# Output weights scaled in place of gates, norms and copies moved between engines, in a two-layer attention, recurrence and mixture kernel

### What does this kernel compute?

```python
x = x + neighbourhood_attention(ln(x))            # 8 heads, 7x7 window
t = t + experts0(ln(t))                           # 8 experts, top 2, hidden 256, relu
# third block, on y = ln(x):
input_state = silu(y @ Wi + bi)                   # pairs: real, imaginary
gate = silu(y @ Wg + bg)
lam = sigmoid(y @ Wl + bl)
gr, gi = lam * cos(theta), lam * sin(theta)
ir, ii = (1 - lam) * inp2[..., 0], (1 - lam) * inp2[..., 1]
hr1, hi1 = complex_scan(ir, ii, gr, gi)           # over rows, and again over columns
hr, hi = hr1 + t(hr2), hi1 + t(hi2)
feat = concatenate([hr, hi])
feat = (feat - mu) * rsqrt(var + 1e-5) * ln_g + ln_b
x = x + feat * gate @ Wo + bo
t = t + experts1(ln(t))                           # 8 experts, top 2, hidden 512, gelu
```

### What was edited?

- The gates of the third block are no longer multiplied by the gain and the bias of the feature norm. GpSimd multiplies the output weights by them instead, into two new tiles, during the attention. ScalarE makes the gates before it copies the scanned state.
- In the third block VectorE finishes the real state before it adds the parts of the imaginary one, and turned features go to banks 5 and 7.
- All rows of a norm are normalised by VectorE; before, ScalarE did two of the four from the second norm on. For the third and fourth norm the next activation table is loaded ahead of the copies of the turned rows.
- In the attention, all exponentials come before the copies of weight units 2 and 3; units 4 and 5 get their high part from a converting DMA instead. The last sum of values stands ahead of both projections, and VectorE scales all four tiles before it adds the residuals. The rotation tables are made in pieces between the maxima.
- The low part of the third block's weights moves into the first mixture. The output of expert 6 (of 0 to 7) is weighed in two halves.
- At the start, the column table is loaded ahead of the identity, small products of zeros stand around the first turned rows, and mask products are made later for two of the four banks.

```diff
--- before.py
+++ after.py
@@ -66,7 +66,7 @@
 UNITS = 12
-CAST_FROM = 6
+CAST_FROM = 4
 QUADRANT = 32
@@ -167,7 +167,7 @@
         gate_d = sb("gate_d", [P, TILES, EXPERTS])
-        minus_mean = sb("minus_mean", [P, TILES])
+        wo_gain, wo_bias = sb("wo_gain", [P, 2, P]), sb("wo_bias", [P, 2, P])
         weight_b = sb("weight_b", [P, 2, TOKENS])
...
@@ -292,8 +291,8 @@
                 sp.dma_start(x_tok[:, :, :], x.rearrange("(n p) c -> p n c", p=P)).then_inc(ld_x, 16)
+                sp.dma_start(col[:, :], cols).then_inc(ld_cols, 16)
                 sp.dma_start(ident[:, :], identity).then_inc(ld_id, 16)
-                sp.dma_start(col[:, :], cols).then_inc(ld_cols, 16)
                 sp.dma_start(attn_raw[:, :], attn_w).then_inc(ld_attn, 16)
@@ -352,12 +351,17 @@
                 pool.wait_ge(split_hi, 1)
-                nc.gpsimd.tensor_tensor(gate_w[:, :, 1, :], gate_raw, gate_w[:, :, 0, :].bitcast(F32), ALU.subtract)
-                for u in range(4):
+                nc.gpsimd.tensor_tensor(gate_w[:, :, 1, :], gate_raw, gate_w[:, :, 0, :].bitcast(F32),
+                                        ALU.subtract).then_inc(split_lo, 1)
+                for u in range(2):
                     split_low(u)
-                pool.wait_ge(split_hi, 2)
-                nc.gpsimd.tensor_tensor(conv_lo[:, :], conv_raw[:, 0:640], conv_hi[:, :].bitcast(F32),
-                                        ALU.subtract).then_inc(split_lo, 1)
+                pool.wait_ge(ld_conv, 16)
+                for n, at in enumerate((COL_LNG, COL_LNB)):
+                    for g in range(2):
+                        nc.gpsimd.tensor_scalar((wo_gain, wo_bias)[n][:, g, :], conv_raw[:, 640 + P * g:768 + P * g],
+                                                col[:, at + g:at + g + 1], None, ALU.mult).then_inc(wo_scaled, 1)
+                for u in range(2, 4):
+                    split_low(u)
@@ -368,7 +372,8 @@
                             pool.wait_ge(f["acc_step"], e)
-                            for own in (pair(0), pair(1)):
+                            for half, own in enumerate((pair(0), pair(1))):
+                                pool.wait_ge(f["y_weighted"], e + 1 + half)
                                 nc.gpsimd.tensor_tensor(acc[:, own], acc[:, own], term[:, 0, own], ALU.add).then_inc(f["acc_step"], 1)
@@ -378,13 +383,15 @@
                 split_low(5)
+                pool.wait_ge(split_hi, 2)
+                nc.gpsimd.tensor_tensor(conv_lo[:, :], conv_raw[:, 0:640], conv_hi[:, :].bitcast(F32),
+                                        ALU.subtract).then_inc(split_lo, 1)
                 accumulate(0, (1, 2))
...
                 pool.wait_ge(residual_ready, 2 * TILES)
-                pool.wait_ge(norm_ready, 2 * TILES)
-                pool.wait_ge(norm_act, 4)
+                pool.wait_ge(x_lo_ready, 6)
                 nc.gpsimd.tensor_tensor(
@@ -434,13 +441,6 @@
-                def norm_rows(k):
-
-                    act.wait_ge(mean_scaled, k)
-                    for n in (2, 3):
-                        nc.scalar.activation(x_norm[:, n, :], x_tok[:, n, :], ACT.Identity, bias=minus_mean[:, n:n + 1],
-                                             scale=rstd[:, n:n + 1]).then_inc(norm_act, 1)
-
                 def high_rows(k):
@@ -510,13 +510,11 @@
                 exps(2)
+                exps(3)
                 split_high(2)
                 split_high(3)
-                exps(3)
                 act.wait_ge(ld_conv, 16)
                 nc.scalar.activation(conv_hi[:, :], conv_raw[:, 0:640], ACT.Copy).then_inc(split_hi, 1)
-                split_high(4)
-                split_high(5)
                 load_table(ACT.Sqrt)
@@ -540,16 +538,14 @@
                 std_dev(1, COL_EPS5)
-                norm_rows(1)
                 high_rows(1)
...
                 std_dev(2, COL_EPS6)
-                norm_rows(2)
+                load_table(ACT.Silu)
                 high_rows(2)
-                load_table(ACT.Silu)
                 act.wait_ge(z_in_psum, 1)
@@ -566,21 +562,13 @@
                                              scale=trig[:, m:m + 1]).then_inc(first_turned, 1)
-                act.wait_ge(scanned, 1)
-                nc.scalar.activation(slot(V_I), ps[:, 0, :], ACT.Copy).then_inc(state_copied, 1)
                 for n in range(2):
...
                                          bias=col[:, COL_BG + n:COL_BG + n + 1]).then_inc(gate_ready, 1)
-
-                def scale_gates(place, at):
-                    for n in range(2):
-                        act.wait_ge(gate_ready, n + 1)
-                        nc.scalar.activation(place[:, n, :], slot(GATE0 + n), ACT.Copy,
-                                             scale=col[:, at + n:at + n + 1]).then_inc(gate_scaled, 1)
-
-                scale_gates(gate_gain, COL_LNG)
-                scale_gates(gate_bias, COL_LNB)
+                act.wait_ge(scanned, 1)
+                nc.scalar.activation(slot(V_I), ps[:, 0, :], ACT.Copy).then_inc(state_copied, 1)
+
                 act.wait_ge(gates_in_psum, 1)
@@ -590,9 +578,8 @@
                 std_dev(3, COL_EPS5)
-                norm_rows(3)
+                load_table(ACT.Gelu)
                 high_rows(3)
-                load_table(ACT.Gelu)
                 mixture(1, ACT.Gelu)
@@ -622,11 +609,7 @@
                         link(nc.vector.reciprocal(rstd[:, two], std[:, two]))
-                        if k >= 1 and half == 1:
-                            nc.vector.scalar_tensor_tensor(minus_mean[:, two], mean_var[:, two, 0], -1.0, rstd[:, two],
-                                                           ALU.mult, ALU.mult).then_inc(mean_scaled, 1)
-                        own = (2 * half, 2 * half + 1) if k == 0 else (half,)
-                        for n in own:
+                        for n in (2 * half, 2 * half + 1):
                             nc.vector.tensor_scalar(x_norm[:, n, :], x_tok[:, n, :], mean_var[:, n, 0:1], rstd[:, n:n + 1],
@@ -634,7 +617,7 @@
-                nc.vector.memset(x_lo[:, :].bitcast(F32), 0.0).then_inc(warm_ready, 1)
+                nc.vector.memset(h_lo[:, 0, :].bitcast(F32), 0.0).then_inc(warm_ready, 1)
                 dve.wait_ge(ld_x, 16)
@@ -678,25 +661,28 @@
-                for n in range(4):
+                def rotations(m):
+                    cm, sm = rot_c[:, m:m + 1], rot_s[:, m:m + 1]
+                    low, high = slice(1, m + 1), slice(m + 1, 2 * m + 1)
+                    nc.vector.tensor_scalar(rot_t[:, 0:m], rot_s[:, low], sm, None, ALU.mult)
+                    link(nc.vector.tensor_scalar(rot_t[:, 8:8 + m], rot_s[:, low], cm, None, ALU.mult))
+                    nc.vector.scalar_tensor_tensor(rot_c[:, high], rot_c[:, low], cm, rot_t[:, 0:m], ALU.mult, ALU.subtract)
+                    link(nc.vector.scalar_tensor_tensor(rot_s[:, high], rot_c[:, low], sm, rot_t[:, 8:8 + m], ALU.mult, ALU.add))
+
+                for n in range(3):
                     head_maxima(n)
-                max_rows(1)
-
-
                 nc.vector.memset(rot_c[:, 0:1], 1.0)
...
                 link(nc.vector.tensor_copy(rot_c[:, 1:2], trig[:, 1:2]))
-                for m in (1, 2, 4, 8):
-                    cm, sm = rot_c[:, m:m + 1], rot_s[:, m:m + 1]
-                    low, high = slice(1, m + 1), slice(m + 1, 2 * m + 1)
-                    nc.vector.tensor_scalar(rot_t[:, 0:m], rot_s[:, low], sm, None, ALU.mult)
-                    link(nc.vector.tensor_scalar(rot_t[:, 8:8 + m], rot_s[:, low], cm, None, ALU.mult))
-                    nc.vector.scalar_tensor_tensor(rot_c[:, high], rot_c[:, low], cm, rot_t[:, 0:m], ALU.mult, ALU.subtract)
-                    last = nc.vector.scalar_tensor_tensor(rot_s[:, high], rot_c[:, low], sm, rot_t[:, 8:8 + m], ALU.mult, ALU.add)
-                    link(last)
+                rotations(1)
+                head_maxima(3)
+                rotations(2)
+                rotations(4)
+                max_rows(1)
+                rotations(8)
                 nc.vector.memset(rot_t[:, 0:1], 0.0).then_inc(rot_ready, 1)
@@ -711,6 +697,7 @@
                                                 ALU.mult).then_inc(attn_ready, 1)
+                for b in range(B):
                     for n in (2 * b, 2 * b + 1):
@@ -807,7 +794,11 @@
                             low_part(n)
-                        weigh(e, term[:, e % 2, :], e % 2, e - 1 if e >= 2 else None)
+                        if e < EXPERTS - 2:
+                            weigh(e, term[:, e % 2, :], e % 2, e - 1 if e >= 2 else None)
+                        else:
+                            for half in range(2):
+                                weigh(e, term[:, 0, pair(half)], 0, e - 1, pair(half))
                         weights_out(e + 1, (e + 1) % 2, True)
@@ -849,25 +840,25 @@
                 nc.vector.tensor_tensor(slot(S_R), ps[:, 5, :], slot(VI_S), ALU.subtract).then_inc(state_turned, 1)
-                dve.wait_ge(turned_by_pool, 4)
```

(75 more changed lines are left out.)

### What does the profiler show before the change?

One profiled execution on the slowest core, in us unless ns is written; L12 is line 12 of the kernel. 1 busy time (PEld: TensorE's weight loads), 2 busy tenths in 40 slices (PEclk: granted clock), 3 DMA queues, 4 the chain that ended last, 5 costly groups with the idle time before them and its releaser, 6 DMA issues. The chain is left out here.

```text
span 146.5 us, 2326 instructions
## 1 busy us (share of the span) xinstructions
PE 131.6 (90%) x779; PEld 103.6 (71%) x779; DVE 109.1 (74%) x303; ACT 106.6 (73%) x191; POOL 66.0 (45%) x59
## 2 busy tenths in 40 slices
PE   6999899968999999968951999999999999999992
PEld 4556467655788888747731799987888888888871
DVE  1866764966669999987389879769996596596572
ACT  3596657995599999911997650499998988988900
POOL 7293770294005693550379623000999833033030
PEclk9999999999999999999995599999999999999998
DMA  4799999970000000000000000000000000000002
GB/s 106 178 321 407 404 409 411 408 308 10 0 0 0 4 0 0 0 0 2 0 0 0 4 0 0 0 0 4 2 0 0 0 2 2 4 0 0 0 0 72
DMA packets 4570, 11.20 MB, mean 76 GB/s; under 512 B 698, under 2 KB 1978, under 8 KB 4558
## 3 DMA queue, kind: packets, MB, share of 16 engines
q1 hardware_dynamic: 3694, 7.91, 15.5%
q0 software_dynamic: 864, 3.15, 5.7%
HBM read 10.79 MB, written 0.26 MB: 75 GB/s over the span
## 5 line engine op out<-in xcount | busy, mean ns | idle before, releaser
L350 POOL TENSOR_TENSOR w_lo<-w_raw,w_hi 128x1024 fp32r<-128x1024 f32 x12 | 28.4, 2394 | 36.7 <-DVE comb_parts L768 24.6
L539 ACT ACTIVATE h_hi<-ps,col 128x512 fp32r<-128x512 f32 x48 | 34.5, 719 | 3.7 <-PE ps L1107 0.4
L540 ACT ACTIVATE ps<-ps,col 128x512 f32<-128x512 f32 x48 | 33.1, 690 | 0.0
L778 DVE TENSOR_TENSOR h_lo<-ps,h_hi 128x512 fp32r<-128x512 f32 x48 | 30.9, 685 | 1.1 <-ACT ps L540 0.4
L375 POOL TENSOR_TENSOR acc<-acc,term 128x512 f32<-128x512 f32 x10 | 13.0, 1296 | 17.6 <-DVE term L797 17.3
L900 PE MATMUL ps<-h_lo,w_hi 128*128 128x512 f32 x48 | 19.2, 399 | 0.5 <-DVE h_lo L778 0.5
L797 DVE SCALAR_TENSOR_TENSOR term<-ps,col,weight_b 128x512 f32<-128x512 f32 (+1 forms) x18 | 12.3, 690 | 9.6 <-PE ps L900 9.4
L896 PE MATMUL ps<-h_hi,w_hi 128*128 128x512 f32 x48 | 19.1, 398 | 0.0
L1103 PE MATMUL ps<-x_hi,w_hi 128*128 128x512 f32 x48 | 19.1, 397 | 0.0
L1107 PE MATMUL ps<-x_lo,w_hi 128*128 128x512 f32 x48 | 19.0, 395 | 0.0
L1104 PE MATMUL ps<-x_hi,w_lo 128*128 128x512 f32 x48 | 18.7, 389 | 0.0
(11 more groups left out here) (196 smaller groups left out, 243.9 us busy)
## 6 DMA issues: line engine op xcount, KB each, us to landing
w_raw<-in_ffn_w SPq DMA_DIRECT2D x12, 512.0 KB, 17.1
w_hi<-in_ffn_w POOLq DMA_DIRECT2D x6, 512.0 KB, 12.5
conv_raw<-in_conv_w SPq DMA_DIRECT2D x1, 448.0 KB, 13.2
attn_raw<-in_attn_w SPq DMA_DIRECT2D x1, 320.0 KB, 3.6
x_tok<-in_x SPq DMA_DIRECT2D x1, 256.0 KB, 2.8
out<-x_tok SPq DMA_DIRECT2D x2, 128.0 KB, 1.9
row<-in_rows SPq DMA_DIRECT2D x1, 140.0 KB, 3.3
ident<-in_identity SPq DMA_DIRECT2D x1, 64.0 KB, 2.5
```

What stands on the lines that cost most here:

```text
L350: nc.gpsimd.tensor_tensor(w_lo[:, u, :], w_raw[:, u, :], w_hi[:, u, :].bitcast(F32), ALU.subtract).then_inc(w_lo_ready, 1)
L539: nc.scalar.activation(h_hi[:, n % H_SLOTS, :], bank, func, bias=bias).then_inc(f["h_ready"], 1)
L540: nc.scalar.activation(bank, bank, func, bias=bias).then_inc(f["h_whole"], 1)
L778: nc.vector.tensor_tensor(h_lo[:, n % H_SLOTS, :], ps[:, H_BANKS[n % H_RING], :], h_hi[:, n % H_SLOTS, :].bitcast(F32), ALU.subtract).then ...
```

### How fast was the old version?

| | |
|---|---|
| median of 3 runs | 148.84 us (148.11 to 149.04) |
| profiled execution, its own time | 148.29 us |
| span of its instructions | 146.5 us |
| TensorE (matmul) busy | 131.6 us, 90% |
| VectorE busy | 109.1 us, 74% |
| ScalarE busy | 106.6 us, 73% |
| GpSimd busy | 66.0 us, 45% |
| granted TensorE clock, mean | 0.974 of 2.4 GHz |

### Did it help?

The edit saved 2.4% of the run time.

The kernel after takes 145.06 us (median of 8 runs, 144.91 to 145.34) against 148.9 us for the kernel before in the same runs (8 runs, 148.11 to 150.62). The ratio is 0.9755, 95% interval 0.9735 to 0.9775, so the change makes the kernel faster by about 2.45%.

A forecast was written before the change was run, and what follows sets the result against it. Three engines at once bind the mixtures, so only handovers shorten, where TensorE mostly waits for ScalarE or VectorE. Terms sum to 4.2 us, less about 0.3 us for small waits: 148.84 becomes 144.9 us, between 143.6 and 146.8 us.

The forecast's parts named there:

- Mixtures keep their length: Both mixtures: bound by three engines at once, so they keep their length and only the handovers around them can shorten.
- halved weighing: Expert output weighed in halves: gives 0.3 us at the end of the first mixture and nothing in the last.
- All of the 1.43 us wait before the last sum of ones comes off: End of attention: with weight copies behind the last exponentials, TensorE's whole 1.43 us idle time goes.
- The start gains 0.1 us: Start of the kernel: the changes there give 0.1 us.
- The rotation tables fit into gaps: Attention: the prediction as given has no term for the rotation tables.
- small waits: No place named: about 0.3 us taken off the summed gain for small waits that appear.
- The value sum ahead of the projections gives 0.6 us: End of attention: last value sum moved ahead, all scaling first, brings the second image's norm forward by a further 0.6 us.
- Norms made by VectorE give 0.25 us: Norms: VectorE makes the last rows about 0.25 us sooner than ScalarE did.
- the earlier table load 0.35 us: After the third norm: table load ahead of the copies brings the third block's first activation about 0.35 us sooner.
- the fourth norm loses 0.1 us: After the fourth norm: the table load was hidden already, so 0.1 us of loss is booked.
- Third block gains 1.3 us since the scalings are gone: Third block: gates without two scalings free TensorE about 1.7 us sooner; the statistics start about 1.3 us sooner.
- the state sums bind once TensorE is done in time: Third block: with TensorE freed sooner, the state sums bind; the imaginary one ends near 85.1 us.

### Why the forecast of about 4 us was right, and which of its steps were not

The measured 145.06 us fell beside the predicted 144.9, from 148.9 us. **The outcome has two main causes, both changes of order.** The first is the end of the attention: with the old order of projection and value sums put back the kernel took 146.42 us, and with the weight copies put back ahead of the last exponentials 146.2 us, each over 1 us above 145.06. The second is the third block, where the gates are now made ahead of the copy of the scanned state: with that alone put back the kernel took 146.57 us, 1.5 us more. The change that gives the kernel its name, scaled output weights in place of scaled gates, is worth nothing by itself: with ScalarE's four scalings put back the kernel took 145.05 us. In what follows, the lead is the time by which the trace of after is ahead of that of before at the same instruction.

- **Mixtures keep their length: right.** The lead over the kernel before was 3.09 us at the first expert product of the last mixture and 2.96 us at the last residual. The first mixture changed it by 0.16 us (1.23 to 1.39); the forecast had 0.3 us for halved weighing, so that term was about twice too large.
- **All of the 1.43 us wait before the last sum of ones comes off: the mechanism held, the size was 1.13 us.** With the copies put back that sum began 1.13 us later; without them TensorE still waits 0.28 us for the exponentials. Nothing of it shows between the two traces, where that sum begins at 30.67 us in both: a loss at the start, a loss with the rotation tables and 0.4 us that only this execution lost (all three below) ate it.
- **The start gains 0.1 us: wrong, the kernel loses about 0.35 us.** Two mask products set between the query and key products make that loss: with them ahead again the first scores came at 11.39 instead of 11.72 us. The term of 0.1 us stood there without a working and left this out: the products around such a mask start 0.31 to 0.33 us apart and not 0.23 us. The trace of after shows a larger loss, 0.76 us at the first maxima (14.46 against 13.70 us), since it caught an execution that started slowly: four other traced kernels with the same code at the start have these maxima at 14.03 to 14.09 us. The other 0.4 us belong to that execution and not to the change.
- **The rotation tables fit into gaps: not priced, and a loss of about 0.4 us.** The lead went from -0.76 at the first maxima to -1.14 us at the third set of scores. In after, VectorE copied the second image's row maxima at 25.27 us, though TensorE had turned them by 24.84 us; it was still making tables. The four other traces with the same code at the start have the third set of scores at 25.65 to 25.72 us, about 0.4 us further behind than their first maxima as well. The cause was argued from the trace and not run. The prediction's 0.3 us for small waits was meant for such losses and was spent by this one.
- **The value sum ahead of the projections gives 0.6 us: right in kind, the size was 0.95 us.** From the last sum of ones to the last row statistics the kernel took 5.94 us, and 6.89 us with the old order put back.
- **Norms made by VectorE give 0.25 us, the earlier table load 0.35 us, the fourth norm loses 0.1 us: right in kind, 0.7 us instead of 0.5 us in all.** The lead grew by 0.21 us from the attention's statistics to the first gate logits, by 0.47 us over the third norm with its table load, and by 0.05 us from the features' statistics over the fourth norm instead of falling. These were read from traces and not run. A further 0.17 us were lost between the first activation and the first scan of the third block, and 0.13 us over the last mixture.
- **Third block gains 1.3 us since the scalings are gone: the size was right (1.35 us, a lead of 1.69 us at the first scan and 3.04 us at the statistics), its reason wrong.** That the state sums bind once TensorE is done in time came true: TensorE waits for them 0.76 and 0.66 us in after. But what made TensorE late was not the two scalings. Before, TensorE was idle from 75.1 to 80.1 us while ScalarE had the state copy and then the gates, and its granted clock fell from 2.4 to 1.2 GHz. It made the gate products at that rate and was done only after the features were ready. From the first scan to the statistics the kernels need:

| kernel | gates | scalings | scan to statistics |
|---|---|---|---|
| before | late | yes | 10.12 us |
| before, TensorE's idle time filled | late | yes | 9.27 us |
| after, gates late | late | no | 10.50 us |
| after, scalings put back | early | yes | 8.76 us |
| after | early | no | 8.77 us |

Late gates cost 1.7 us in these traces with no scaling at all (10.50 - 8.77; 1.5 us by the medians), and scalings cost nothing behind early gates. In this kernel half clock costs only where TensorE ends last: products whose result nobody reads, put into its idle time, took 0.85 us off this stretch of the kernel before and brought 148.79 down to 147.43 us. With early gates an execution at half clock from 77 to 79 us, its bias product at 2.04 instead of 1.10 us, reached the statistics after 8.76 us, and two more that fell to a clock of 0.51 to 0.64 between 77 and 81 us, with the weight copies or the projection order put back, after 8.77 us. The rest, 0.5 us between 9.27 and 8.76, goes with VectorE's new order: it waited for GpSimd's product before (0.48 us in before, 0.54 us in the filled kernel) and has other additions there now. That split was read from the rows, not run alone. The Trainium skill, page "TensorE: Matmul & The Clock Gate", section "What's actually happening", says that the throttled rate is the default and that activity releases it; the trace agrees, as the clock fell while TensorE did nothing and stayed at 1.00 when that idle time was filled.

- **The total: in part luck.** The forecast of 3.9 us was for the median, and the medians fell by 3.84 us; the spans of the two profiled executions fell by only 3.0. About 0.9 us of the agreement is owed to the kernel before running 0.6 us above its profiled execution and the kernel after 0.27 us below its own. Of the 0.9 us by which the sum was above the spans, 0.4 us is the slow start of the profiled execution of after and 0.45 us the start's own term, a loss of 0.35 us where a gain of 0.1 stood. The other terms missed in both directions and cancelled: the copies gave 0.3 us and halved weighing 0.15 us less than forecast, and small waits, the rotation tables among them, cost 0.7 us where 0.3 us stood, while the value sum gave 0.4 us and the norms 0.2 us more.

### What carries over to other kernels?

When an engine starts late, ask first what stands ahead of its input in the other engine's queue: moving two gate activations ahead of one copy did what removing four scalings did not. An order whose work is the same can still cost at each boundary, so price a product set between others with its gaps, from a row where such a pair stands. Two single traces of one kernel can stand 0.4 us apart from their start on, so compare a milestone over several traces before giving such a difference to the change. And keep a ledger of leads at milestones through both traces: it shows gains and losses that cancel at one place, which the total hides.

### What was not expected of the hardware?

A VectorE instruction of one element per partition took 1.08 us where its like took 0.22 to 0.23 us. In the timeline of after:

```profile
17.04 4.66 POOL L349 TENSOR_TENSOR w_lo<-w_raw,w_hi 128x1024 fp32r<-128x1024 f32 x2 [0.72 <-ACT w_hi L453]
...
20.63 1.08 DVE L669 SCALAR_TENSOR_TENSOR rot_c<-rot_c,rot_t 128x1 f32<-128x1 f32 x1
...
21.64 0.23 DVE L670 SCALAR_TENSOR_TENSOR rot_s<-rot_c,rot_s,rot_t 128x1 f32<-128x1 f32 x1
```

The first of the two ends at 21.71 us (20.63 + 1.08), and GpSimd's two long subtractions end at 21.70 us (17.04 + 4.66). In the trace with the scalings put back the same pair ends at 21.30 and 21.29 us. The Trainium skill, page "SBUF — State Buffer", section "Who interferes with whom", says that a VectorE instruction with two inputs in SBUF, the on-chip memory, contends with a GpSimd instruction that reads SBUF, and that the ports they share are an exclusive lock; the rows agree, since this is the first table instruction with two such inputs. No run took GpSimd's work away, so the cause of the 0.85 us is not shown by an experiment. Where the rows are read so, tiny instructions put into a gap of VectorE wait for a long one of GpSimd, here ahead of the fourth maxima.

The table load took 1.28 us wherever it stands in these traces. Ahead of the third block in after the first activation behind it starts 1.29 us after the load does (67.92 to 69.21 us), with no idle time on either side.
